# Rounding constants of an FP4 quantisation: from a mask and a maximum on VectorE to a square and an affine step on ScalarE

## What was changed

`binades` and `magics` of the activations leave DVE. In their place ACT makes the number that is added: the square of the scaled value, and then an affine function of it (scale 0.1786 x 2^22, bias 1.25 x 2^22), both in one stage `steps` with a semaphore between them. It is written in BF16 instead of F32. The steps of ACT's order are placed between its layer-norm applications, SiLUs and copies. The quantisation of the weights (`table_step`) is left as it was.

```diff
-    def binades(self, dve, i, a, m):
-        dve.eng.wait_ge(self.scaled, i + 1)
-        dve.mark(dve.eng.tensor_scalar(m.bitcast(I32), a.bitcast(I32), 0x7F800000, None, ALU.bitwise_and),
-                 self.name, "binades", i)
-
-    def magics(self, dve, i, m):
-
-        dve.eng.wait_ge(*dve.done(self.name, "binades", i))
-        dve.mark(dve.eng.tensor_scalar(m, m, 1.0, MAGIC, ALU.max, ALU.mult), self.name, "magics", i)
+    def steps(self, act, i, a, m, floor):
+        act.wait_ge(self.scaled, i + 1)
+        act.activation(m, a, ACT.Square).then_inc(self.squared, 1)
+        act.wait_ge(self.squared, i + 1)
+        act.activation(m, m, ACT.Identity, bias=floor, scale=GROWTH * 2 ** 22).then_inc(self.stepped, 1)
 
     def adding(self, dve, i, a, m):
-        dve.eng.wait_ge(*dve.done(self.name, "magics", i))
+        dve.eng.wait_ge(self.stepped, i + 1)
         dve.mark(dve.eng.scalar_tensor_tensor(a, a, BELOW, m, ALU.mult, ALU.add), self.name, "added", i)
...
-    q6f = lambda g: q6[:, g].rearrange("p a c -> p (a c)").bitcast(F32)
+    q6b = lambda g: q6[:, g].rearrange("p a c -> p (a c)")
...
     "scalar": """
...
-        apply5.0 place_weight.8 apply5.1 xT5.0 apply5.2 silus.00 silus.01 apply5.3 xT5.1 silus.10 silus.11 xT5.2
-        silus.20 silus.21 hidden_copy.00 xT5.3 silus.30 silus.31 hidden_copy.01 hidden_copy.10 hidden_copy.11
-        hidden_copy.20 hidden_copy.21 hidden_copy.30 hidden_copy.31""",
+        apply5.0 place_weight.8 x_steps.0 apply5.1 xT5.0 apply5.2 x_steps.1 silus.00 silus.01 apply5.3 xT5.1 x_steps.2 silus.10 silus.11 h_steps.00 h_steps.01 xT5.2 x_steps.3
+        silus.20 h_steps.10 silus.21 hidden_copy.00 xT5.3 h_steps.11 silus.30 silus.31 hidden_copy.01 h_steps.20
+        hidden_copy.10 hidden_copy.11 h_steps.21 h_steps.30 hidden_copy.20 h_steps.31 hidden_copy.21 hidden_copy.30
+        hidden_copy.31""",
```

More of the change, by code:

```diff
@@ L45 @@
 MAGIC = 1.5 * 2 ** 22
+GROWTH, FLOOR = 0.1786, 1.25
 BELOW = 1.0 - 2.0 ** -24
@@ L120 @@
         shift5.0 ratios.2 lin_add.1 reciprocals.3 stats5.1 x_peaks.0 moments5.1 x_scales.0 stats4b.2
-        x_inverses.0 guard5.1 moments4b.2 ratios.3 guard4b.2 centre.2 x_binades.0 shift5.1 x_magics.0 x_adding.0
+        x_inverses.0 guard5.1 moments4b.2 ratios.3 guard4b.2 centre.2 shift5.1 x_adding.0
         lin_add.2 x_peaks.1 stats5.2 x_scales.1 stats4b.3 x_inverses.1 moments5.2 moments4b.3 guard5.2 guard4b.3
[L123 to L132, removed]
+        centre.3 shift5.2 x_adding.1 lin_add.3 x_peaks.2 stats5.3 x_scales.2 moments5.3
+        x_inverses.2 guard5.3 gating5.00 h_peaks.00 shift5.3 h_scales.00 x_adding.2
+        h_inverses.00 gating5.01 x_peaks.3 h_peaks.01 x_scales.3 h_scales.01 x_inverses.3 h_inverses.01 gating5.10 h_adding.00 h_peaks.10 h_scales.10 x_adding.3 h_adding.01 h_inverses.10 gating5.11 gating5.20 h_peaks.11 h_scales.11 h_peaks.20 h_inverses.11 h_scales.20 h_adding.10 h_inverses.20 gating5.21 h_peaks.21 h_adding.11 h_scales.21 gating5.30 h_inverses.21 h_peaks.30 h_scales.30 gating5.31 h_adding.20 h_peaks.31 h_taking.20
+        h_inverses.30 h_scales.31 h_inverses.31 h_adding.21 h_taking.21 h_adding.30 h_taking.30 h_adding.31 h_unscaling.30 h_taking.31
         h_unscaling.31 down_add.0 down_add.1 down_add.2 down_add.3""",
@@ L300, in __init__ @@
         self.scaled, self.rounded, self.ready = (sem(f"{name}_{n}") for n in ("scaled", "rounded", "ready"))
-        self.ready_late = sem(name + "_ready_late")
+        self.squared, self.stepped, self.ready_late = (sem(f"{name}_{n}") for n in ("squared", "stepped", "ready_late"))
     def peaks(self, dve, i, x):
@@ L402, in decoder @@
     dl, mag, ph, turn, red, cs, states = (probs[0:NS, 0, n, :] for n in range(7))
-    half_pi, small = sb("half_pi", [NS, 1]), sb("small", [P, 1])
+    half_pi, small, floor = sb("half_pi", [NS, 1]), sb("small", [P, 1]), sb("floor", [P, 1])
     taps, spectrum = sb("taps", [P, P]), sb("spectrum", [P, 2, P])
@@ L424, in decoder @@
     k6f = lambda g: k6[:, g].rearrange("p a b c -> p (a b c)").bitcast(F32)
-    q6f = lambda g: q6[:, g].rearrange("p a c -> p (a c)").bitcast(F32)
+    q6b = lambda g: q6[:, g].rearrange("p a c -> p (a c)")
     sequence = lambda room, j, at: room(j // GB)[:, (at + j % GB) * IN:(at + j % GB + 1) * IN]
-    hidden, h_a, h_m = (lambda j: sequence(k6f, j, 0)), (lambda j: sequence(k6f, j, GB)), (lambda j: sequence(q6f, j, 0))
+    hidden, h_a, h_m = (lambda j: sequence(k6f, j, 0)), (lambda j: sequence(k6f, j, GB)), (lambda j: sequence(q6b, j, 0))
     x_at, m_at = 2 * GB * IN, GB * IN
     x_q, x_a = (lambda g: k6f(g)[:, x_at:x_at + W]), (lambda g: k6f(g)[:, x_at + W:x_at + 2 * W])
-    x_m = lambda g: q6f(g)[:, m_at:m_at + W]
+    x_m = lambda g: q6b(g)[:, m_at:m_at + W]
     x_blocks = lambda g: xn[:, g].rearrange("p b (n k) -> p (b n) k", k=QB)
@@ L1147, in x_inverses @@
                 qx.inverses(own, g)
[L1149 to L1153, removed]
             def x_adding(g):
@@ L1173, in h_inverses @@
                 qh.inverses(own, GB * g + b)
[L1175 to L1180, removed]
             def h_adding(g, b):
@@ L1217, in _ @@
                 "stats5": stats(n5, x4_ready), "moments5": moments(n5), "guard5": guard(n5), "shift5": shift(n5),
[L1218 to L1221, removed]
+                "x_peaks": x_peaks, "x_scales": x_scales, "x_inverses": x_inverses, "x_adding": x_adding,
+                "gating5": gating5, "h_peaks": h_peaks, "h_scales": h_scales, "h_inverses": h_inverses, "h_adding": h_adding,
                 "h_taking": h_taking, "h_unscaling": h_unscaling,
@@ L1263, in cosines @@
             def cosines():
-                act.wait_ge(half_set, 3)
+                act.wait_ge(half_set, 4)
                 act.wait_ge(*own.done("phases", PHASES - 1))
@@ L1394, in silus, with x_steps, h_steps @@
                 act.activation(gate_s[:, j % 2, :], banks.of[("gu", 0), j][:, 0:IN], ACT.Silu).then_inc(silu_ready, 1)
+            def x_steps(g):
+                qx.steps(act, g, x_a(g), x_m(g), floor[:, 0:1])
+            def h_steps(g, b):
+                j = GB * g + b
+                qh.steps(act, j, h_a(j), h_m(j), floor[:, 0:1])
             def place_weight(i):
@@ L1433, in _ @@
                 "xT5": copies(turned, "turn5", xT5_ready, lambda g: xT[:, g]),
-                "place_weight": place_weight, "silus": silus, "hidden_copy": hidden_copy,
+                "place_weight": place_weight, "silus": silus, "hidden_copy": hidden_copy, "x_steps": x_steps,
+                "h_steps": h_steps,
             })
@@ L1449, in constants @@
                 pool.memset(small[:], 1e-6).then_inc(half_set, 1)
+                pool.memset(floor[:], FLOOR * 2 ** 22).then_inc(half_set, 1)
             def key_zeros(g, i):
```

## What the kernel has to compute

```python
_GRID = [0.0, 0.5, 1.0, 1.5, 2.0, 3.0, 4.0, 6.0]
_MID = [0.25, 0.75, 1.25, 1.75, 2.5, 3.5, 5.0]

def fp4_quant_dequant(x):
    xb = x.reshape(shape[:-1] + (shape[-1] // 16, 16))
    scale = jnp.max(jnp.abs(xb), axis=-1, keepdims=True) / 6.0
    scale = jnp.maximum(scale, jnp.float32(1e-12))
    xn = xb / scale
    idx = jnp.searchsorted(_MID, jnp.abs(xn))
    q = _GRID[idx] * jnp.sign(xn) * scale
    return q.reshape(shape)

gate = fp4_linear(x, w_gate)      # 128 -> 352
y = fp4_linear(x, w_up)           # 128 -> 352
h = jax.nn.silu(gate) * y
return fp4_linear(h, w_down)      # 352 -> 128
```

## Baseline

| | |
|---|---|
| time, median of 2 runs | 195.22 us (192.52 and 197.92) |
| the profiled execution: own time | 191.78 us |
| its span on the slowest core (1) | 189.9 us (cores 185.7 to 189.9) |
| busy over the span | PE 79%, DVE 74%, ACT 57%, POOL 41% |
| page, busy tenths of DVE, last 10 of 40 slices | 9999999991 |
| page, busy tenths of POOL, last 10 of 40 slices | 2777789610 |
| page, busy tenths of ACT, last 10 of 40 slices | 0263332211 |
| page, granted PE clock in tenths, last 10 of 40 slices | 9666999678 |

### One profiled run, no edit

How to read it: one execution, slowest core, us unless ns; L and a number is a source line. 1 busy time by engine, 2 the same in 40 slices (tenths; PEclk the granted TensorE clock), 3 DMA queues, 4 the chain that set the end, 5 groups by cost and what they waited for, 6 DMA issues and landing times.

```text
span 189.9 us, 3371 instructions; the slowest of 8 cores (185.7 to 189.9 us)
## 1 busy us (share of the span) xinstructions
PE 150.3 (79%) x1080; PEld 107.9 (57%) x1080; DVE 140.6 (74%) x450; ACT 107.6 (57%) x280; POOL 77.0 (41%) x118
## 2 busy tenths in 40 slices
PE   0038899998876999999999999978864387865784
PEld 0026688665554567777767787856642244434673
DVE  3648878745897696985436606649999999999991
ACT  5366277675830157776886698799880263332211
POOL 8468517657420000001213502132442777789610
PEclk9999999999997899999999999999999666999678
DMA  4897003569998200000000000000000000000003
GB/s 55 215 262 257 0 0 126 140 162 260 223 191 208 61 9 12 7 5 3 0 3 0 2 0 3 0 0 2 0 3 0 0 0 0 2 0 0 0 3 112
DMA packets 14498, 11.04 MB, mean 58 GB/s; under 512 B 1616, under 2 KB 13680, under 8 KB 14480
## 3 DMA queue, kind: packets, MB, share of 16 engines
q1 hardware_dynamic: 14480, 10.82, 22.4%
HBM read 6.95 MB, written 3.74 MB: 56 GB/s over the span
## 4 chain that ended last, share of the span: by engine, by line
PE 46%; DVE 25%; DMA 12%; ACT 5%; POOL 4%; issue 4%; SPq 3%; POOLq 0%; DVEq 0%; ACTq 0%
DMA x<-in_x 5%; DMA s_q<-q 4%; PE bank L662 4%; PE bank L643 4%; PE bank L707 4%; PE bank L647 4%; DVE wide L1077 3%; DVE n_st L255 3%; PE bank L824 3%; POOL n_rs L271 2%; DMA q<-s_q 2%; PE bank L622 2%; PE bank L520 2%; PE bank L626 2%; PE bank L844 2%
## 5 line engine op out<-in xcount | busy, mean ns | idle before, releaser
L271 POOL TENSOR_TENSOR n_rs<-n_ve,neg_half 128x2 f32<-128x2 f32 x28 | 20.1, 725 | 65.5 <-DVE n_ve L266 62.8
L281 ACT ACTIVATE xn<-x,n_nb,n_rs 128x128 f32<-128x128 f32 x40 | 17.6, 492 | 11.7 <-DVE n_nb L275 11.6
L1002 DVE TENSOR_REDUCE nm<-bank 128x4 f32<-128x480 f32 x32 | 19.4, 652 | 5.4 <-PE bank L626 5.0
L1325 ACT ACTIVATE probs<-bank 120x512 f32<-120x512 f32 x32 | 17.6, 603 | 8.4 <-PE bank L647 8.3
L824 PE MATMUL bank<-guT,xT 128*128 128x352 f32 x32 | 14.1, 601 | 3.7 <-ACT xT L1237 3.7
L255 DVE BATCH_NORM_STATS2 n_st<-x 128x6 f32<-128x128 f32 x48 | 12.1, 308 | 4.8 <-DMA x<-in_x 4.5
L622 PE MATMUL bank<-pen,identb 128*128 128x480 bf16 x32 | 12.7, 397 | 3.1 <-DMA q<-s_q 2.4
L958 DVE TENSOR_TENSOR x<-bank,x 128x256 f32<-128x256 f32 x12 | 5.1, 422 | 11.8 <-PE bank L512 8.0
L1237 ACT COPY xT<-bank 128x256 f32<-128x256 f32 x24 | 8.8, 377 | 8.0 <-PE bank L503 8.0
L626 PE MATMUL bank<-k,q 96*128 96x240 bf16 x64 | 12.9, 285 | 0.0
L824 PEld LDWEIGHTS bank<-guT,xT 128*128 128x128 f32 x32 | 7.6, 248 | 8.8 <-ACT xT L1237 4.7
(11 more groups left out here) (225 smaller groups left out, 435.1 us busy)
## 6 DMA issues: line engine op xcount, KB each, us to landing
k<-s_k SPq DMA_DIRECT2D x8, 192.0 KB
q<-s_q SPq DMA_DIRECT2D x4, 384.0 KB, 5.0
s_k<-k SPq DMA_DIRECT2D x2, 384.0 KB, 3.8
s_q<-q SPq DMA_DIRECT2D x4, 192.0 KB, 3.9
all_late<-in_all_late SPq DMA_DIRECT2D x1, 755.0 KB, 11.5
all_rows<-in_all_rows SPq DMA_DIRECT2D x1, 576.0 KB, 9.6
x<-in_x SPq DMA_DIRECT2D x4, 128.0 KB, 6.4
ctx<-in_ctxT SPq DMA_DIRECT2D x1, 512.0 KB, 10.7
```

The costliest lines, as they stand in the source:

```text
L271: pool.tensor_tensor(self.rs[:, g, :], self.ve[:, g, :], self.half[:], ALU.pow).then_inc(self.rstd_ready, 1)
L281: last = act.activation(out[:, b, :], x[:, b, :], ACT.Identity, bias=self.nb[:, g, b:b + 1], scale=self.rs[:, g, b:b + 1])
L1002: dve.tensor_reduce(nm[:, g, b, :, 2 * i:2 * i + 2].rearrange("p j s -> p s j"), banks.of["peak", u][:, 0:4 * LC].rearrange("p (s j k) -> ...
L1325: act.activation(probs[:, j % 2, 4 * i:4 * i + 4, :].rearrange("p h q -> p (h q)"), banks.of["score", u][0:LC, :], ACT.Exp, scale=float(HD ...
```

## On the chip

Change in run time: +1.4%.

The changed kernel takes 195.08 us (median of 11 runs, 192.66 to 199.26), the kernel before, run beside it, 192.48 us (10 runs). The ratio is 1.0135, with a 95% interval of 1.0078 to 1.0192: slower by 1.4%, about 2.6 us. Forecast was 189.5 us, faster. Some executions of every kernel here are some per cent longer at a lower granted clock: the medians include them, the ratios leave them out, and of the kernel with one instruction in each step it was such an execution that was profiled.

What follows compares the result with a forecast made beforehand. DVE was taken to bound the kernel: 7 to 8 us freed, 3 us lost to POOL, PE and handovers, about 4.5 us kept. From 192.5 (fast) and 195.2 us (median) that gave 189.5 us, range 185.5 to 194.0.

Steps and rivals of the forecast that it cites:

- That the last part is bound by VectorE: From 162 to 178 us DVE is busy 8.00 of every 8 us, so its work is on the path almost to the end.
- That 7 to 8 us of VectorE's time are freed: 24 instructions leave DVE; their rows sum to 11.0 us, but spans overlap or include waiting, so 7 to 8 us occupied time.
- That ScalarE takes about 10 us more and has room for them: ACT gets 24 instructions, about 10 us at 465 ns each; over some 40 us it has 5 of 8 us free.
- That POOL, PE and the handovers (POOL scales, ScalarE makes the constant, VectorE adds it) together cost about 3 us: POOL's unchanged work, PE's products and two dependent ACT instructions per rounding take back 3 us of DVE's freed time.
- That ScalarE's order might block: A waiting `steps` ahead of a SiLU or transposed copy idles DVE: 0.5 us for each of twelve, 6 us, 196 us or more.
- The end: After POOL's last two scalings DVE has ten instead of fourteen steps, less one handover through ACT: about 1 us gained.

## Review

### Why the prediction was wrong

The main cause of the measured outcome is where the new steps stand in ScalarE's fixed order. Three of them were put behind instructions that wait for other engines (a norm application twice, a SiLU once), so they began late though their input and ScalarE were free, and VectorE, in its own fixed order, stood at the additions that need their result: for 9.0 us on the slowest core, 7.7 us on the mean of the eight, where it had waited 0.1 us before. The stretch from POOL's first scaling of the activations to the core's end took 44.4 us before and 46.7 us with the change (means of the eight cores). With only two of these steps moved ahead of the norm applications, and nothing else changed, the kernel took 0.9918 of the time of before (0.9877 to 0.9960) instead of 1.0135, and the stretch fell to 43.2 us; with the first hidden values' steps and the fourth group's moved too, 0.986 (0.9763 to 0.9956, from 4 runs) and 41.3 us.

- *That the last part is bound by VectorE:* right for the kernel before, which shows 8.00 us busy of 8 us in two windows and two waits of 1.6 and 0.2 us. It did not stay so: after the change the same windows show 5.2 and 5.8 us.
- *That 7 to 8 us of VectorE's time are freed:* right; its busy time fell by 7.6 us (slowest cores; 8.1 us on the mean). The rows of the removed instructions sum to 11.0 us, but their spans overlap those of their neighbours: the time in which one of them alone kept VectorE busy was 7.9 us.
- *That ScalarE takes about 10 us more and has room for them:* the size was right (10.3 us). The conclusion was the step that failed. Free time of 5 us in 8 is an average and does not say that the engine is free when the step's input lands. Its idle time was time spent waiting, inside an order: the ScalarE that was idle at 149.20 us, when the second group's scaled values landed, could not take them until 151.01 us.
- *That POOL, PE and the handovers (POOL scales, ScalarE makes the constant, VectorE adds it) together cost about 3 us:* this term of the sum was too small. In the stretch VectorE's busy time fell by 8.1 us (39.6 to 31.5, mean of the cores), and its time without work rose by 10.4 us (4.8 to 15.2). In the sum it should have been some 10 us instead of 3. The sum also started from about 194 us, between the two times then known, where the kernel before took 192.48 us.
- *That ScalarE's order might block:* the strongest way to the other side was told with its mechanism, and it was the one that came. It was priced at 0.5 us for each of twelve steps, evenly. Its sum does not come out either: 6 us lost of 7 to 8 leave a small gain, and the 196 us that it named need the 3 us of the other term lost besides, and the slower of the two starting times. The waits were few and long: 1.8, 2.0 and 1.8 to 2.1 us for three steps on every core, and 1.3 us for a fourth on the slowest core alone, where the clock of PE's fourth product was 0.60 and not 1.00. The price was to be had from the orders and the timeline of before, in which the second group's scaled values land at 151.15 us, and the third group's norm application, behind which their step was put, waits 1.33 us for its shift and ends at 153.07 us:

```profile
150.53 0.62 POOL L318 TENSOR_TENSOR k<-xn,qx_rs 128x256 f32<-128x256 f32 x1 [0.88 <-DVE qx_rs L314]
...
152.19 0.88 ACT L281 ACTIVATE xn<-x,n_nb,n_rs 128x128 f32<-128x128 f32 x2 [1.33 <-DVE n_nb L275]
```

- *What the prediction had no term for:* the wait goes on through the other engines. The addition of the third group stands ahead of a gating that frees PE's banks, so PE's second product began 15.1 us after the first scaling instead of 12.2, on every core of both profiles. The fourth SiLU waits for that product, and hidden steps stand behind this SiLU.
- *PE's clock:* it had no term either. The eight matmuls that the profile lists for one group's gate and up product took 5.03 us where the granted clock was 0.50 (1.2 GHz) and 2.60 us where it was 1.00 (2.4 GHz). The third product ran at 1.00 on all eight cores before and at 0.60 on six of them after, and the four products together took 15.5 us on the mean of the cores instead of 13.8. That is up to 1.7 us more on top, but not the cause: with the two steps moved they still took 15.2 us, and the stretch was 3.5 us shorter. The Trainium skill, in "TensorE: Matmul & The Clock Gate", Part 1 on the clock gate, says that the gate either halves the pulses or passes all; the ratio of 5.03 to 2.60, 1.93, agrees with it.
- *The end:* right only up to VectorE's last multiplication. From the start of POOL's last two scalings to that multiplication it took 6.7 us before and 5.5 us after, on every core: 1.2 us gained where 1 us was forecast. The gain in the hidden values is real too: from the fourth group's product to those last scalings it took 10.4 us before and 6.9 to 8.5 us after. So of the 5.5 us by which the fourth product was late, 1.4 us were left at the last multiplication. But from there to the core's end it took 5.5 us before and 6.4 us after on the mean, which takes 0.9 of the 1.2 us back: after the change it was 7.5 us on the slowest core, where PE's clock was 0.60, and 5.2 and 5.5 us on the two cores where it was 1.00. With the two steps moved it was 6.4 us too, so this is no part of what moving them gained.

The length of the handover itself is the smaller part. With one instruction in each step instead of two (the square left out) and the order kept, the kernel took 1.0053 of before (0.9958 to 1.0148), and the waits at the second and third addition stayed at 1.3 and 1.5 us. With only the hidden values' constants made by ScalarE, so eight of twelve handovers, it took 0.9937 (0.9881 to 0.9994). The BF16 type of the constant and table loads are not behind the loss: VectorE's addition of 352 columns took 613 ns on average against 610 with F32, and ScalarE loads a table seven times in both kernels. What stays open is how much of the further gain comes by way of PE's clock, as no run held it fixed: when more steps were moved than the first two, the four products took 14.2 us instead of 15.2, so up to 1.0 of the 2 us between these two orders may be the clock's.

### What to carry to other kernels

Where every engine has a fixed order, moving work to a less busy engine is two decisions: which engine, and between which of its instructions. Before the move, take the time at which the new instruction's input lands, and look what the receiving engine waits for then: an instruction that waits for a later event, placed ahead, adds its whole wait, and idle share does not show it. If the change comes out slower although the giving engine was the bottleneck, look first at waits of the giving engine for the receiving one, and move the few steps with the longest waits; here two moved names turned 1.4% slower into 0.8% faster.

### What the runs showed of the hardware

A handover through ScalarE was longer than the 0.45 us for each instruction that was forecast: for 352 columns the square took 0.50 us and the affine step 0.59 us, and from the start of the square at 163.44 us to the start of the addition at 164.59 us it took 1.15 us.

```profile
L325 ACT ACTIVATE q<-q,floor 128x352 bf16<-128x352 bf16 x8 | 4.7, 588 | 0.3
L323 ACT ACTIVATE q<-k 128x352 bf16<-128x352 f32 x8 | 4.0, 497 | 2.7 <-POOL k L314 2.7
...
L325 ACT ACTIVATE q<-q,floor 128x256 bf16<-128x256 bf16 x4 | 2.0, 507 | 0.1
L323 ACT ACTIVATE q<-k 128x256 bf16<-128x256 f32 x4 | 1.6, 412 | 3.9 <-POOL k L314 3.9
```

And where the affine step alone was left and read the F32 values itself (core 3):

```profile
L323 ACT ACTIVATE q<-k,floor 128x352 bf16<-128x352 f32 x8 | 4.6, 586 | 4.1 <-POOL k L314 4.1
```

(Groups of ACT by line and form from 142 us on; busy us and mean ns of one.) The affine step, with its bias from a 128x1 tile, is 91 to 95 ns longer than the square at the same width. The type of what it reads is not the reason: 588 ns from BF16, 586 ns from F32. No run tells the bias tile from the function. The Trainium skill, in "ScalarE: Activation LUTs", rules for kernel authors, gives about 0.3 us for an instruction with such a bias and about 0.83 ns for each element, which makes an estimate of 0.59 us for 352 and 0.51 us for 256 columns; the trace's 588 and 507 ns agree.
